# A third-order interaction network on one Trainium2 core: chunk 0's copies, roundings and products in another order, and x's first 32 rows in a transfer of their own

## The chip, the cores and the metric

The kernel runs on one core of one Trainium2 chip. The metric is the time of the device in microseconds (us), the median of several runs; lower is better. A core has five engines that run side by side and meet only at semaphores: TensorE (PE; its weight loads are shown as PEld), VectorE (DVE), ScalarE (ACT), GpSimd (POOL) and SyncE (SP), which here only issues transfers. Each engine takes its own instructions strictly in the order in which the program lists them, so an instruction that waits holds up all that stand behind it on its engine.

## What is computed

x has shape (512, 32, 64): 512 batch rows, 32 fields, 64 embedding columns.

```python
def _cin_layer(W, b, xk, x0):
    return jnp.einsum('ohm,bhd,bmd->bod', W, xk, x0) + b[None, :, None]
h1 = _cin_layer(W1, b1, x0, x0)
h2 = _cin_layer(W2, b2, h1, x0)
h3 = _cin_layer(W3, b3, h2, x0)
stacked = jnp.concatenate([h1, h2, h3], axis=1)
pooled = stacked.sum(axis=2)
return pooled @ W_out + b_out
```

The result is one number for each batch row. W1 is 64x32x32, W2 and W3 are 64x64x32, all float32.

## The kernel before

**The algebra.** Only the sum over units reaches the output, so the weights are folded first: W3 with its output column into 64x32 numbers, W2 with those into a 32x32 form for each field. What is left is a product of pairs of fields of x with folded weights. Pairs are made by matmuls with 0/1 matrices ("rolls"), whose results are squared, or multiplied by x; there are four kinds of such tiles: CC and DD (squares of the two rolled sums) and AC and AD (rolled sum times x). Every tile is split into a rounded part (z_hi) and the rest (z_lo), and the weights likewise (w_hi, w_lo), so that three fast matmuls replace a float32 one.

**The tiling.** The batch is cut into 8 granules of 4 chunks ("quads"); a chunk is a tile of 128 partitions by 1024 columns, 32 chunks in all. For each chunk, in this order or nearly:

- SP copies x's 32 rows of the quad four times into x_rep (rep, line 202) and four kinds of 32 rows (x rounded, its rest, x squared rounded, its rest) into stack (stack_kinds, line 207). The four kinds of a granule are made by ACT and POOL in parts (x_high, square_high, square_full, lines 356 to 364; x_low, sq_low, lines 278 to 287).
- PE makes the rolled sums CC and DD (roll, line 620) in the PSUM tensor sums, and accumulates the output of a chunk in acc (lows, rounded, rest, lines 712 to 726).
- DVE multiplies the sums by x_rep (product, line 505: z of AC, then of AD) and subtracts for the rest of the squares (square_low, line 519).
- ACT squares the sums twice, rounded and whole (squared, line 366), rounds z of AC (ac_high, line 376), and squares the finished accumulator with a bias (uv_out, line 382).
- POOL rounds z of AD (ad_high, line 289) and subtracts for the rest of AC and AD (low_of, line 295).

**What is different at the start.** Before the first chunk the folded weights have to be made. PE folds them (lines 636 to 653), ACT copies them out of PSUM in four banks (q_weights, line 399) while DVE copies the other half (line 541), DVE adds both orders of each pair (both_orders, line 547, and on to line 564; the semaphore is sym_done), and PE turns the sums into the final weights (turn, line 674: first for CC, then for the other three). These are rounded to w_hi by ACT (lines 429 and 431), and DVE subtracts for w_lo (lines 567 and 571). Chunks 0 and 1 don't use stack for their rolls but first_roll (line 656), a matmul on x_rep. Chunk 0 has an order of its own on PE (the branch early, line 743 on), with turn_late (line 688), which makes the last weights (low, beta), in its middle. ACT's and DVE's programs for it are written out by hand (lines 389 to 454 and 529 to 575), and chunks 1 and 2 have exceptions: for them z of AD is rounded not by POOL but by DVE, in a second product that writes z_hi (line 517; argument rounded), and ACT waits for that (ad_hi) before it squares DD, since it overwrites the sums.

**The queues around it.** SP issues W3, W2 and x's first granule (load_x(0), line 223), waits until x is there, then issues rep(0, 0), the load of granule 1, and the rest (lines 226 to 235). In the granules it goes on quad by quad: next_rep (line 242), then next_stack (line 250), whose fourth kind for a new granule waits for POOL's sq_low.

## Time and profile before

| | us |
|---|---|
| median of 3 runs | 267.07 |
| lowest and highest of them | 266.61, 267.28 |
| the profiled execution, its own time | 266.2 |
| its span, first to last instruction | 264.2 |

The views below are all of the one profiled execution, and their times count from the start of its span. "Idle before" is the time for which an engine had nothing to do just before an instruction, followed by what ended it; "issue" means that nothing in the profile shows what it waited for. The time of one instruction is from its start to its end; the next of the same engine can start a little before that end.

### The profile page before, as it was taken

What the parts mean: (1) busy time and instruction counts of PE and PEld (TensorE: products, weight loads), DVE (VectorE), ACT (ScalarE), POOL (GpSimd) and SP (SyncE); (2) the same over time, 40 slices, a digit from 0 to 9 for tenths busy, and PEclk for the clock granted to TensorE, in tenths of its full rate; (3) what the DMA queues carried; (4) which work ended last, traced back from release to release, by engine and by line L of the source; (5) the groups of instructions that cost most, each with busy time, mean ns of one, the idle gap of its engine ahead of it and who ended that gap; (6) DMA issues with size and microseconds to landing.
All of it is one profiled execution on the core that took longest, in us unless ns stands there. A gap on an engine that the chain in (4) does not pass through costs nothing.

```text
span 264.2 us, 4134 instructions
## 1 busy us (share of the span) xinstructions
PE 250.0 (95%) x1318; PEld 205.0 (78%) x1318; DVE 205.0 (78%) x222; ACT 215.6 (82%) x240; POOL 229.2 (87%) x127
## 2 busy tenths in 40 slices
PE   0879969999999999999999999999999999999996
PEld 0857558887888888888888888888888888888885
DVE  0156589868887888888887888789987888888892
ACT  1387868998889988998889888998899888887762
POOL 6458778899989999899989998999989998877880
PEclk9997999999999999999999999999999999999998
DMA  5789894588988987685769677685764576700000
GB/s 141 171 203 215 204 239 97 129 195 194 222 197 202 235 184 160 159 194 127 170 148 214 143 161 174 144 196 128 166 154 110 131 169 159 159 0 2 0 0 0
DMA packets 30415, 39.61 MB, mean 150 GB/s; under 512 B 21424, under 2 KB 21888, under 8 KB 30400
## 3 DMA queue, kind: packets, MB, share of 16 engines
q1 hardware_dynamic: 29408, 38.95, 64.0%
q10 hardware_dynamic: 768, 0.46, 0.7%
q8 instruction: 8, 0.13, 0.2%
q0 software_dynamic: 224, 0.01, 0.1%
q14 instruction: 7, 0.06, 0.1%
HBM read 5.85 MB, written 0.00 MB: 22 GB/s over the span
## 4 chain that ended last, share of the span: by engine, by line
PE 89%; ACT 3%; DVE 3%; issue 2%; DMA 2%; SPq 0%; ACTq 0%
PE acc L721 21%; PE acc L725 21%; PE acc L722 21%; PE sums L626 10%; PE acc L715 5%; PE acc L716 5%; DMA x_all<-W 2%; PE acc L649 1%; PE sums L651 1%; DVE z L512 1%; PE acc L637 1%; PE sums L660 1%; ACT sums L374 1%; PE acc L638 1%; DVE uv_sum L612 1%
## 5 line engine op out<-in xcount | busy, mean ns | idle before, releaser
L297 POOL TENSOR_TENSOR z_lo<-z,z_hi 128x1024 fp32r<-128x1024 f32 x64 | 153.9, 2409 | 18.6 <-ACT z_hi L380 15.9
L521 DVE TENSOR_TENSOR z_lo<-sums,z_hi 128x1024 fp32r<-128x1024 f32 x64 | 78.1, 1220 | 36.3 <-ACT sums L374 35.7
L721 PE MATMUL acc<-z_hi,w_hi 128*128 128x512 f32 x256 | 100.4, 392 | 0.1
L722 PE MATMUL acc<-z_hi,w_lo 128*128 128x512 f32 x256 | 100.1, 391 | 0.0
L373 ACT ACTIVATE z_hi<-sums 128x1024 fp32r<-128x1024 f32 x62 | 63.6, 1026 | 27.1 <-DVE z L512 23.9
L512 DVE TENSOR_TENSOR z<-sums,x_rep 128x1024 f32<-128x1024 f32 x64 | 77.8, 1216 | 2.5 <-PE sums L660 1.4
L725 PE MATMUL acc<-z_lo,w_hi 128*128 128x512 f32 x256 | 79.1, 389 | 0.0
L374 ACT ACTIVATE sums<-sums 128x1024 f32<-128x1024 f32 x62 | 63.3, 1022 | 0.0
L721 PEld LDWEIGHTS acc<-z_hi,w_hi 128*128 128x128 f32 x256 | 48.4, 189 | 10.8 <-ACT z_hi L380 0.6
L722 PEld LDWEIGHTS acc<-z_hi,w_lo 128*128 128x128 f32 x256 | 48.4, 189 | 10.0
L725 PEld LDWEIGHTS acc<-z_lo,w_hi 128*128 128x128 f32 x256 | 48.0, 188 | 10.0
L626 PE MATMUL sums<-stack,rolls 128*128 128x512 f32 x120 | 37.2, 391 | 2.3 <-DVE z_lo L521 2.3
L526 DVE TENSOR_REDUCE uv_sum<-uv 128x1024 f32 (+1 forms) x31 | 37.5, 1209 | 0.0
L386 ACT ACTIVATE uv<-acc,beta 128x1024 f32<-128x1024 f32 x31 | 34.4, 1109 | 0.0
L380 ACT ACTIVATE z_hi<-z 128x1024 fp32r<-128x1024 f32 x32 | 33.6, 1049 | 0.0
L293 POOL CAST z_hi<-z 128x1024 fp32r<-128x1024 f32 x29 | 30.3, 1046 | 0.0
L626 PEld LDWEIGHTS sums<-stack,rolls 128*128 128x128 f32 x120 | 22.1, 188 | 8.1 <-issue 3.6
L715 PE MATMUL acc<-stack,low_hi 128*128 128x512 f32 x64 | 25.0, 391 | 0.0
L716 PE MATMUL acc<-stack,low_lo 128*128 128x512 f32 x64 | 24.9, 389 | 0.0
L286 POOL TENSOR_TENSOR parts<-parts 128x1024 fp32r<-128x1024 f32 x8 | 19.3, 2414 | 3.3 <-issue 3.3
L281 POOL TENSOR_TENSOR parts<-x_all,parts 128x1024 fp32r<-128x1024 f32 x7 | 16.9, 2408 | 0.0
L715 PEld LDWEIGHTS acc<-stack,low_hi 128*128 128x128 f32 x64 | 12.0, 188 | 3.2 <-issue 0.8
(93 smaller groups left out, 138.4 us busy)
## 6 DMA issues: line engine op xcount, KB each, us to landing
x_rep<-x_all SPq DMA_DIRECT2D x128, 128.0 KB, 2.3
stack<-parts SPq DMA_DIRECT2D x128, 128.0 KB, 2.3
x_all<-x SPq DMA_DIRECT2D x8, 512.0 KB, 4.0
x_all<-W SPq DMA_DIRECT2D x4, 256.0 KB, 5.9
z<-W ACTq DMA_DIRECT2D x1, 256.0 KB, 7.1
rolls_f<-rolls_in ACTq DMA_DIRECT2D x2, 64.0 KB, 7.2
turns<-turns_in SPq DMA_DIRECT2D x1, 128.0 KB, 2.8
turns<-turns_in ACTq DMA_DIRECT2D x1, 64.0 KB, 7.0
```

What stands on the lines that cost most here:

```text
L297: nc.gpsimd.tensor_tensor(z_lo[:, s, t, :], z[:, s, t - AC, :], z_hi[:, s, t, :].bitcast(F32), ALU.subtract).then_inc(LO[t], 1)
L373: nc.scalar.activation(z_hi[:, s, t, :], bank, ACT.Square).then_inc(rounded, 1)
L374: nc.scalar.activation(bank, bank, ACT.Square).then_inc(whole, 1)
L512: nc.vector.tensor_tensor(z[:, s, t - AC, :], flat(sums[:, t - AC, :, :]), x_rep[:, ng, :], ALU.mult).then_inc(ac_done if t == AC else ad_ ...
L521: nc.vector.tensor_tensor(z_lo[:, s, t, :], flat(sums[:, t, :, :]), z_hi[:, s, t, :].bitcast(F32), ALU.subtract).then_inc(LO[t], 1)
L526: nc.vector.tensor_reduce(uv_sum[:, g, bass.ds(G * BJ, BJ)], uv[:, s, :].rearrange("p (j d) -> p j d", d=EMB), AX_X, ALU.add).then_inc(sum ...
L626: mm = nc.tensor.matmul(sums[:, t, h, :], rolls[:, t, :], stack[:, g, h * BANK:(h + 1) * BANK], start=True, stop=True)
L715: nc.tensor.matmul(out(h), low_hi[:], cut, start=start, stop=False)
L716: mm = nc.tensor.matmul(out(h), low_lo[:], cut, start=False, stop=False)
L721: nc.tensor.matmul(out(h), w_hi[:, t, :], cut, start=start, stop=False)
L722: nc.tensor.matmul(out(h), w_lo[:, t, :], cut, start=False, stop=False)
L725: return nc.tensor.matmul(out(h), w_hi[:, t, :], z_lo[:, s, t, h * BANK:(h + 1) * BANK], start=False, stop=t == AD)
```

## The change

x's first granule is loaded in two transfers: the first 32 rows, with the semaphore first_x_in, and the other 96, with x0_in. SP issues the copies of the first quad as soon as the 32 rows are there, and waits for the rest only before the copies of the second quad. All other readers of the granule wait for both.

On ACT, the copies for v_rep and rolls leave their places between the four banks of the folded weights and go behind the copy of low; squaring x of granule 1 (square_high(1, 1)) goes there too, from behind the copy of beta. Rounding CC's weights comes before squaring DD. Rounding the other three weights goes from ACT to DVE. The whole square of x of granule 1 comes one chunk earlier. On DVE, chunk 0's AC product comes before the rest of CC's weights. For chunks 1 and 2, z of AD is rounded by POOL as for all others, and the second product of DVE is gone, as are the waits of ACT and SP for it.

```diff
--- before.py
+++ after.py
@@ -145,7 +145,7 @@
         first_ready, rest_ready = sem("first_ready"), sem("rest_ready")
         low_hi_done, low_ready = sem("low_hi_done"), sem("low_ready")
 
-        x0_in, x_in = sem("x0_in"), sem("x_in")
+        first_x_in, x0_in, x_in = sem("first_x_in"), sem("x0_in"), sem("x_in")
         x0_hi_done, x_hi_done, x_lo_done = sem("x0_hi_done"), sem("x_hi_done"), sem("x_lo_done")
         sq_done, sq_hi_done, sq_lo_done = sem("sq_done"), sem("sq_hi_done"), sem("sq_lo_done")
         stack_in = [sem(f"stack_in{g}") for g in range(QUADS)]
@@ -220,11 +220,15 @@
                 sp.dma_start(w3_sb[some, :], w3_dram[:, half * MM:(half + 1) * MM]).then_inc(w3_in[half], 16)
             for half, some in enumerate((up, down)):
                 sp.dma_start(w2_sb[some, :], w2_dram[:, half * MM:(half + 1) * MM]).then_inc(w2_in[half], 16)
-            load_x(0, x0_in)
-            sp.wait_ge(x0_in, 16)
+
+            for some, landed in ((slice(0, FIELDS), first_x_in), (slice(FIELDS, P), x0_in)):
+                sp.dma_start(x_cols(0).rearrange("p (j d) -> p j d", d=EMB)[some], x_dram[0][some]).then_inc(landed, 16)
+            sp.wait_ge(first_x_in, 16)
 
             rep(0, 0)
             load_x(1, x_in)
+            sp.wait_ge(x0_in, 16)
+            sp.nop(nofuse=True)
             rep(0, 1)
             sp.dma_start(turns[:, EXCESS_C:, :].rearrange("p t c -> p (t c)"), turns_in[:, P:]).then_inc(excess_in, 16)
             rep(0, 2)
@@ -242,8 +246,6 @@
                 def next_rep(g):
 
                     sp.wait_ge(ad_done, QUADS * G + g + 1)
-                    if first:
-                        sp.wait_ge(ad_hi, g + 1)
                     sp.nop(nofuse=True)
                     rep(G + 1, g)
 
@@ -286,9 +288,10 @@
                 nc.gpsimd.tensor_tensor(parts[:, slot, 3, :].bitcast(F32R), parts[:, slot, 3, :], parts[:, slot, 2, :],
                                         ALU.subtract).then_inc(sq_lo_done, 1)
 
-            def ad_high(n, s):
+            def ad_high(n, s, first):
                 pool.wait_ge(ad_done, n + 1)
-                pool.wait_ge(used[AD], n - 1)
+                if not first:
+                    pool.wait_ge(used[AD], n - 1)
                 pool.nop(nofuse=True)
                 nc.gpsimd.tensor_copy(z_hi[:, s, AD, :], z[:, s, 1, :]).then_inc(ad_hi, 1)
 
@@ -305,6 +308,7 @@
             for rows_to, rows_from in ((own, own), (more, slice(0, HALF))):
                 widen(rows_to, rows_from, own, own)
                 widen(rows_to, rows_from, more, slice(0, HALF))
+            pool.wait_ge(first_x_in, 16)
             pool.wait_ge(x0_in, 16)
             nc.gpsimd.tensor_copy(parts[:, 0, 0, :].bitcast(F32R), x_cols(0)).then_inc(x0_hi_done, 1)
             pool.wait_ge(x0_hi_done, 1)
@@ -332,8 +336,7 @@
                     if last and g == QUADS - 1:
                         continue
                     low_of(n, s, AC)
-                    if not (first and g < 2):
-                        ad_high(n, s)
+                    ad_high(n, s, first and g == 0)
                     low_of(n, s, AD)
                     if first and g == 1:
                         sq_low(1, 1)
@@ -393,6 +396,7 @@
                 some = slice(at, at + FIELDS)
                 nc.scalar.activation(v_w2[some, 0:FIELDS], acc[FIELDS:UNITS, 1, 0:FIELDS], ACT.Copy).then_inc(v_copied_low, 1)
                 nc.scalar.activation(v_w2[some, FIELDS:WIDE], acc[FIELDS:UNITS, 1, 0:HALF], ACT.Copy).then_inc(v_copied_low, 1)
+            act.wait_ge(first_x_in, 16)
             act.wait_ge(x0_in, 16)
             square_high(0, 0)
 
@@ -410,25 +414,16 @@
             q_weights(0)
             act.wait_ge(mix_in, 16)
             nc.scalar.activation(turns[:, MIX_HALF, :], turns[:, MIX, :], ACT.Copy, scale=0.5).then_inc(half_ready, 1)
-            q_weights(1)
-            act.wait_ge(v_copied, 4)
-            act.wait_ge(v_copied_low, 4)
-            nc.scalar.activation(v_rep[:], v_w2[up, 0:FIELDS].unsqueeze(1).to_broadcast((UNITS, QUADS, FIELDS)), ACT.Copy
-                                 ).then_inc(v_whole, 1)
-            q_weights(2)
-            act.wait_ge(rolls_in_sb, 16)
-            nc.scalar.activation(rolls[up].rearrange("p t c -> p (t c)"), rolls_f[up, 0:2 * P], ACT.Copy).then_inc(rolls_ready, 1)
-            q_weights(3)
+            for bank in range(1, G_BANKS):
+                q_weights(bank)
 
 
             act.wait_ge(c_rolled, 1)
             nc.scalar.activation(z_hi[:, 0, CC, :], flat(sums[:, CC, :, :]), ACT.Square).then_inc(cc_hi, 1)
+            act.wait_ge(first_turned, 1)
+            nc.scalar.activation(w_hi[:, CC, :], acc[:, 3, 0:P], ACT.Copy).then_inc(first_hi, 1)
             act.wait_ge(d_rolled, 1)
             nc.scalar.activation(z_hi[:, 0, DD, :], flat(sums[:, DD, :, :]), ACT.Square).then_inc(dd_hi, 1)
-            act.wait_ge(first_turned, 1)
-            nc.scalar.activation(w_hi[:, CC, :], acc[:, 3, 0:P], ACT.Copy).then_inc(first_hi, 1)
-            act.wait_ge(rest_turned, 1)
-            nc.scalar.activation(flat(w_hi[:, DD:, :]), acc[:, 2, P:], ACT.Copy).then_inc(rest_hi, 1)
             act.wait_ge(ac_done, 1)
             nc.scalar.activation(flat(sums[:, CC, :, :]), flat(sums[:, CC, :, :]), ACT.Square).then_inc(cc_full, 1)
             ac_high(0, 0, True)
@@ -443,6 +438,14 @@
             act.wait_ge(g_copied_low, G_BANKS)
             nc.scalar.activation(low[:, 2:4, :], pair_weights(0, range(0, 1), False).to_broadcast((P, 2, FIELDS)), ACT.Copy
                                  ).then_inc(low_done, 1)
+            act.wait_ge(v_copied, 4)
+            act.wait_ge(v_copied_low, 4)
+            nc.scalar.activation(v_rep[:], v_w2[up, 0:FIELDS].unsqueeze(1).to_broadcast((UNITS, QUADS, FIELDS)), ACT.Copy
+                                 ).then_inc(v_whole, 1)
+            act.wait_ge(rolls_in_sb, 16)
+            nc.scalar.activation(rolls[up].rearrange("p t c -> p (t c)"), rolls_f[up, 0:2 * P], ACT.Copy).then_inc(rolls_ready, 1)
+            act.wait_ge(x_in, 16)
+            square_high(1, 1)
             act.wait_ge(ad_done, 1)
             nc.scalar.activation(z_hi[:, 0, AD, :], z[:, 0, 1, :], ACT.Copy).then_inc(ad_hi, 1)
             nc.scalar.activation(flat(sums[:, DD, :, :]), flat(sums[:, DD, :, :]), ACT.Square).then_inc(dd_full, 1)
@@ -450,8 +453,6 @@
             nc.scalar.activation(low_hi[:], acc[:, 3, 2 * P:3 * P], ACT.Copy).then_inc(low_hi_done, 1)
             nc.scalar.activation(beta[:], acc[:, 3, 3 * P:3 * P + 2], ACT.Copy).then_inc(beta_ready, 1)
             act.wait_ge(beta_ready, 1)
-            act.wait_ge(x_in, 16)
-            square_high(1, 1)
 
             def granule(G, slot, ahead):
                 first, last = isinstance(G, int) and G == 0, isinstance(G, int) and G == GRANULES - 1
@@ -463,15 +464,12 @@
                     if more:
                         squared(n, s, CC, early)
                         ac_high(n, s, early)
-                    if first and g == 1:
+                    if early:
                         square_full(1, 1)
                     if not early:
                         uv_out(c - 1, s, first and g < 3)
                     if g == 3 and ahead:
                         square_full(G + 2, slot)
-                    if first and g < 2:
-
-                        act.wait_ge(ad_hi, n + 1)
                     if more:
                         squared(n, s, DD, early)
                     if g == 2 and ahead:
@@ -494,6 +492,7 @@
             def sum_x(G, g):
 
                 if isinstance(G, int) and G == 0:
+                    dve.wait_ge(first_x_in, 16)
                     dve.wait_ge(x0_in, 16)
                 else:
                     dve.wait_ge(x_in, 16 * G)
@@ -502,7 +501,7 @@
                                         x_all[:, bass.ds(G * COLS + some * EMB * g, some * EMB)].rearrange("p (j d) -> p j d", d=EMB),
                                         AX_X, ALU.add).then_inc(x_summed, 1)
 
-            def product(n, N, ng, s, t, first, rounded=False):
+            def product(n, N, ng, s, t, first):
 
                 dve.wait_ge(c_rolled if t == AC else d_rolled, n + 1)
                 if t == AC:
@@ -511,10 +510,6 @@
                     dve.wait_ge(LO[t], n - 1)
                 nc.vector.tensor_tensor(z[:, s, t - AC, :], flat(sums[:, t - AC, :, :]), x_rep[:, ng, :],
                                         ALU.mult).then_inc(ac_done if t == AC else ad_done, 1)
-                if rounded:
-                    if n > 1:
-                        dve.wait_ge(used[AD], n - 1)
-                    nc.vector.tensor_tensor(z_hi[:, s, AD, :], flat(sums[:, DD, :, :]), x_rep[:, ng, :], ALU.mult).then_inc(ad_hi, 1)
 
             def square_low(n, s, t):
                 dve.wait_ge(cc_full if t == CC else dd_full, n + 1)
@@ -563,10 +558,12 @@
             nc.vector.tensor_tensor(sym[:, 7, 0:wrap], sym[:, 7, 0:wrap], eight[:, BASE:], ALU.subtract).then_inc(sym_done, 1)
             nc.vector.tensor_tensor(sym[:, 7, wrap:], sym[:, 7, wrap:], eight[:, 0:BASE], ALU.subtract).then_inc(sym_done, 1)
 
+            dve.wait_ge(cc_hi, 1)
+            product(0, 0, 0, 0, AC, True)
             dve.wait_ge(first_hi, 1)
             nc.vector.tensor_tensor(w_lo[:, CC, :], acc[:, 3, 0:P], w_hi[:, CC, :].bitcast(F32), ALU.subtract).then_inc(first_ready, 1)
-            dve.wait_ge(cc_hi, 1)
-            product(0, 0, 0, 0, AC, True)
+            dve.wait_ge(rest_turned, 1)
+            nc.vector.tensor_copy(flat(w_hi[:, DD:, :]), acc[:, 2, P:]).then_inc(rest_hi, 1)
             dve.wait_ge(rest_hi, 1)
             nc.vector.tensor_tensor(flat(w_lo[:, DD:, :]), acc[:, 2, P:], flat(w_hi[:, DD:, :]).bitcast(F32),
                                     ALU.subtract).then_inc(rest_ready, 1)
@@ -593,7 +590,7 @@
                                                 ).then_inc(low_ready, 1)
                     if more:
                         square_low(n, ns, CC)
-                        product(n, N, ng, ns, AD, early, first and g < 2)
+                        product(n, N, ng, ns, AD, early)
                     if not early:
                         sum_uv(c - 1, ns, G if g else G - 1, (g + 3) % 4)
                     if not more:
```

## Rows read from the trace of the kernel before

**Rows 1.** Stretches of the span: busy us of each engine, instructions, granted clock, DMA.

```profile
16.30:38.80 22.50, 18.06 (x78) 11.99 (x77) 15.66 (x22) 16.18 (x26) 15.80 (x8) 0.92 0.93 218
38.80:257.00 218.20, 218.20 (x961) 180.12 (x962) 184.18 (x182) 192.29 (x199) 203.00 (x102) 1.00 0.64 147
```

**Rows 2.** The chain of waits, 16 to 39 us: start us, us, what.

```profile
16.33 1.34 issue
17.67 1.14 PE sums L660 x6
...
21.19 1.23 DVE z L512
...
26.11 1.06 PE sums L660 x4
...
28.98 1.06 ACT parts L361
...
33.04 1.22 DVE z L512
34.25 1.14 DVE z_hi L517
...
37.39 1.24 DVE z_lo L521
...
38.76 0.70 PE sums L626 x2
```

**Rows 3.** The timeline of POOL, 24 to 54 us: start us, us, instruction.

```profile
24.49 4.89 POOL L297 TENSOR_TENSOR z_lo<-z,z_hi 128x1024 fp32r<-128x1024 f32 x2 [0.99 <-ACT z_hi L380]
29.34 2.37 POOL L281 TENSOR_TENSOR parts<-x_all,parts 128x1024 fp32r<-128x1024 f32 x1
32.91 2.39 POOL L297 TENSOR_TENSOR z_lo<-z,z_hi 128x1024 fp32r<-128x1024 f32 x1 [1.20 <-ACT z_hi L380]
35.46 2.38 POOL L297 TENSOR_TENSOR z_lo<-z,z_hi 128x1024 fp32r<-128x1024 f32 x1 [0.16 <-DVE z_hi L517]
40.27 4.96 POOL L297 TENSOR_TENSOR z_lo<-z,z_hi 128x1024 fp32r<-128x1024 f32 x2 [2.42 <-ACT z_hi L380]
45.18 2.40 POOL L286 TENSOR_TENSOR parts<-parts 128x1024 fp32r<-128x1024 f32 x1
...
50.71 1.04 POOL L293 CAST z_hi<-z 128x1024 fp32r<-128x1024 f32 x1
51.83 2.41 POOL L297 TENSOR_TENSOR z_lo<-z,z_hi 128x1024 fp32r<-128x1024 f32 x1
```

**Rows 4.** The timeline of all engines around chunk 4's first roll.

```profile
49.96 0.41 PEld L626 LDWEIGHTS sums<-stack,rolls 128*128 128x128 f32 x2
```

**Rows 5.** The page's table of transfers: count, KB each, median us from issue to landing.

```profile
stack<-parts SPq DMA_DIRECT2D x128, 128.0 KB, 2.3
```

**Rows 6.** The timeline of ACT, 14 to 27 us.

```profile
15.97 0.31 ACT L416 ACTIVATE v_rep<-v_w 64x128 f32<-64x128 f32 x1
...
16.88 0.42 ACT L420 ACTIVATE rolls<-rolls_f 64x256 fp32r<-64x256 f32 x1
17.32 0.48 ACT L403 ACTIVATE x_all<-acc 32x384 f32<-32x384 f32 x1
...
25.87 1.06 ACT L447 ACTIVATE z_hi<-z 128x1024 fp32r<-128x1024 f32 x1 [0.91 <-DVE z L512]
```

**Rows 7.** The timeline of DVE, 17 to 23 us.

```profile
19.84 0.16 DVE L564 TENSOR_TENSOR sym<-sym,eight 128x8 f32<-128x8 f32 x1
...
22.32 0.55 DVE L571 TENSOR_TENSOR w_lo<-acc,w_hi 128x384 fp32r<-128x384 f32 x1
```

**Rows 8.** The timeline of SP's queue, 0 to 20 us.

```profile
3.60 0.60 SPq L199 DMA_DIRECT2D x_all<-x  x1
12.45 2.52 SPq L204 DMA_DIRECT2D x_rep<-x_all  x4
```

**Rows 9.** The stretch of the low granted clock, columns as in the first group.

```profile
20.00:23.00 3.00, 2.95 (x10) 2.52 (x11) 1.89 (x3) 2.00 (x4) 2.87 (x2) 0.50 0.89 217
```

## The prediction

> **What bounds the kernel now.** I read the stretches of the span first. From 38.8 to 257 us PE is busy in every microsecond [rows 1], so nothing that other engines gain there can shorten the run: the end is the moment at which PE's unbroken run begins, plus fixed work. From 16.3 to 38.8 PE is busy for 18.06 of 22.50 us, at a mean granted clock of 0.92 [rows 1]. The 4.4 us of idle time, and what the low clock costs, are all that a new order at the start can win.
>
> Then the chain of waits through that stretch, to see what each hole hangs on [rows 2]. PE stands still from 16.33 to 17.67, until x_rep's first copies are there; chunk 0's AC product starts on DVE at 21.19; PE comes to chunk 1's CC roll at 26.11; ACT squares granule 1's x from 28.98 and only then begins chunk 1's squares; DVE makes chunk 1's AD product from 33.04 and a second, rounding one from 34.25; ACT waits for that one before squaring DD, so DVE has DD's rest only at 37.39 to 38.63, and PE starts the DD roll of chunk 2 at 38.76. From there on it doesn't stop.
>
> Last, what would be late next if PE came earlier. The stack of chunk 4 needs a piece that POOL makes at 45.18 to 47.58 [rows 3]; SP copies it, and PE loads the weights of chunk 4's first roll at 49.96 [rows 4], 2.38 us after POOL's end. A copy of that kind lands a median of 2.3 us after its issue [rows 5], so this weight load follows the landing closely already. **PE can't start chunk 4 earlier than POOL's end plus about 2.4 us, so the whole gain is capped by how far POOL's 45.18 moves.** That is the number I work out.
>
> **The change part by part.**
>
> The folded weights. Two ACT copies leave the queue between the banks, 0.31 and 0.42 us long, with the gap to the next instruction (0.44 for the second) some 0.34 and 0.44 [rows 6]. The last bank starts at 17.32 less 0.78 = 16.54. DVE's sums of both orders hang on it and end at 20.00 [rows 7]; they now end at 19.2.
>
> x in two transfers. The load is issued at 3.60, and the first copies out of it go at 12.45 [rows 8]; PE's first roll starts 5.2 us behind that, at 17.67 [rows 2]. How early the 32 rows land no row shows: bounds are 12.45 (no gain) and 12.45 less three quarters of the 8.85 us since the issue, 5.8. As the big weight loads stand ahead in the same queue I take a value near the late end, 11.0. The first roll could then start at 16.2, but PE's folding ends only at 16.33, so: 16.45, and CC's rounded square ends about 2.2 us later (1.14 for the roll, 1.02 for ACT's square), at 18.6. That is before DVE is free at 19.2, so the exact landing doesn't matter up to 11.7; at 12.45 it would cost 0.7. The second transfer is one more issue of 0.60 [rows 8] in a queue that is far ahead of its data; cost between 0 and 0.6, nearest to 0, I take 0.2. Behind the wait for the other 96 rows stand, on SP, the copies for quads 1 to 3; the first quad's four take 2.52 to issue [rows 8], so SP comes to that wait at 13.5, when the rows of before were there, and the later copies go out some 1.4 us earlier than now, load of granule 1 included.
>
> Chunk 0. The AC product now stands ahead of CC's weights on DVE and starts at 19.2 instead of 21.19: 2.0 earlier. ACT's whole square and rounding of AC follow it: the rounding, which today releases POOL at 24.49 [rows 3] and PE's AC matmuls with it, ends at 22.45. DVE's new copy of the three weights has no row; the nearest is the subtraction of the same 128x384 at 0.55 [rows 7], bounds 0.2 (a third of that) to 1.2 (as a product of 1024 columns), value 0.55. DVE: product to 20.35, CC's rest (a third of the columns) to 20.65, copy 20.5 to 21.1, the others' rest to 21.75, against 22.87 before [rows 7]. PE goes through CC's rounded matmuls (four at 0.23, which is 218.20 us by 961 [rows 1], to 21.6), DD's (from 21.8 to 22.7) and is at AC's by 22.75, against 24.45 with POOL's release before. Gain here 1.7, and the roll at 26.11 [rows 2], turn_late and beta move with it.
>
> Chunk 1. ACT no longer has the squaring of x behind beta, 1.06 long and about 1.0 with the overlap of the next [rows 2]: chunk 1's squares start 1.7 + 1.0 = 2.7 earlier, and DVE's AD product with them, at 30.35. The second product, 1.14, is gone from the chain [rows 2]: DD's squares start 3.8 earlier, at 31.6, and so DD's rest on DVE goes from 37.39 to 33.6. PE could start chunk 2's DD roll at 35.0 instead of 38.76; its own earlier work ends about 34.6. The hole of 2 us is nearly closed. On ACT the moved whole square of granule 1's x (of the size of 28.98's, 1.06) falls into the wait for the AD product; the copies v_rep and rolls and square_high, 0.34 + 0.44 + 1.0, fall partly into the 0.91 us that ACT idled ahead of 25.87 [rows 6]: 25.87 less 0.91, less 2.0, plus 1.8, puts z of AD at 24.7, 1.2 earlier.
>
> POOL. Its second subtraction of chunk 0 follows that rounding, so the next piece goes from 29.34 to 28.15 [rows 3]. From there to 45.18 POOL idles 1.20 + 0.16 + 2.42 = 3.78 us [rows 3]; the change puts two roundings of z into it. The like of these are 1.04 long and 1.12 to the next instruction [rows 3]. POOL's own work would let it start chunk 2's AC rest at 28.15 + 2.37 + 2.39 + 1.12 + 2.38 = 36.4; ACT's rounding, which ended the idle time before 40.27, comes 3.8 earlier, at 36.45. The two tie. From 36.45: 2.40 + 1.12 + 2.38 puts the piece for chunk 4 at 42.35 instead of 45.18. **That is 2.8 us; less 0.2 for the split load, 2.6.** PE alone would be ready 3.7 earlier, so about 0.9 us of idle appears at chunk 4's first roll.
>
> Against those casts speaks a rule of the Trainium skill, "GPSIMD Engine Reference", Key points: for elementwise work VectorE is structurally about twice as fast. The row has POOL's rounding at 1.04 us beside DVE's product of the same size at 1.22 [rows 2, 3], so for one input the trace doesn't bear it out; by the rule the sum would be near nothing (rival 4).
>
> SP's two dropped waits, for the roundings of chunks 0 and 1, stand nowhere in the chain [rows 2]; I count nothing for them.
>
> **The sum.** The profiled execution takes 266.2 with a span of 264.2, so 2.0 lies around the span; less 2.6 it would take 263.6. It lies 0.87 below the median of the runs shown, 267.07; I put the gain on the median: **264.5 us**.
>
> **The rivals.**
>
> 1. The clock falls again. After the stretch with the 1.34 us of idle at 16.33 [rows 2] the granted clock was 0.50, the 1.2 GHz level, from 20 to 23 us, though PE was busy for 2.95 of these 3 us [rows 9]. The change takes most of that idle time out and leaves the same matmuls. If the clock holds, the sum above stands. If it falls in the same place, CC's four and DD's first two matmuls take twice their 0.23 us, and AC's start slips by 1.1 of these 1.4 us: gain 1.5, 265.5 us. The Trainium skill, "TensorE: Matmul & The Clock Gate", The HAM clock gate, says that the throttled clock is the default and that activity releases it; the fall in the trace agrees, and it doesn't say which way this stretch will go.
>
> 2. The 32 rows land no earlier, because the queue ahead of them sets the time: the change doesn't do this part. The product then waits for CC's square, 0.7 later: gain 1.9, 265.2 us. For it speaks the 8.85 us from issue to use; against it, that 12.45 is the end of all 128 rows.
>
> 3. The other side: the 96 rows come later than 12.45, held up by the split or by the first copies, which now run beside them. ACT, POOL and then the folded weights all wait for both semaphores, so each us late costs one us on the path; the copies hidden today are not a cover. It decides from 15.05 on (2.6 late), and is slower by over 0.3% from 15.9; at 16.5 it gives 268.5. Against it: they stand in the queue ahead of the copies.
>
> 4. POOL's roundings cost twice a DVE product, 2.44, instead of 1.12. Two of them add 2.6 to POOL's list: gain 0, 267.0 us. Against it stand the casts of 1.04 [rows 3]; one could only be slower beside DVE, and those ran beside DVE too.
>
> **How the numbers follow.** 0.3% is about 0.8 us, what a measurement can tell here. Chances: the forecast 0.54 (gain 2.2 to 3.3), the clock 0.22 (1.2 to 2.0), rows no earlier 0.07 (1.6 to 2.2), late rows 0.07, slow roundings 0.05, and 0.05 for handoffs that eat most of it. Faster is the first three, 0.83; slower 0.07; the rest, 0.10, within 0.3%. The range keeps the first three: from 267.07 - 3.4 = 263.7 (the unknown copy, the landing and the split at their good ends) to 267.07 - 1.2 = 265.9.
>
> **What would show it.** After the change: sums of both orders ending near 19.2; AC product on DVE ahead of CC's weights, near 19.2; PE's chunk 1 CC roll near 24.4; chunk 2's DD roll near 35 with under 0.5 us of idle ahead of it; POOL's square rest for granule 1 starting near 42.4; and a new hole of PE, 0.5 to 1 us, ahead of chunk 4's first roll near 47.4. The prediction is wrong if POOL's piece doesn't move by 2 to 3 us, if that hole is missing (then PE gains up to 3.7), or if PE stops somewhere behind chunk 4.

## The result, and the profile after

| | median us | ratio to the kernel before, in the same comparison | 95% interval |
|---|---|---|---|
| the change, 5 runs (before: 267.28) | 265.07 | 0.9925 | 0.9897 to 0.9953 |
| again, 8 runs (before: 266.97) | 264.65 | 0.9907 | 0.9871 to 0.9943 |
| a third time, 6 runs (before: 267.49) | 264.32 | 0.9895 | 0.9854 to 0.9936 |

The first line is the result: faster by 2.2 us (1.3 to 2.8 by the interval), where 2.6 was forecast. The ratios and intervals are those of each comparison as a whole; they differ a little from the ratio of the two medians. The two others are runs of the same kernel beside the experiments below. The profiled execution of the first took 264.78 us, with a span of 262.9.

The stretches of the span, of the kernel after, with the columns of [rows 1]:

```profile
16.30:38.80 22.50, 20.84 (x139) 14.40 (x136) 17.53 (x28) 18.92 (x31) 17.76 (x11) 1.00 0.94 224
38.80:257.00 218.20, 217.42 (x959) 179.70 (x959) 182.64 (x183) 189.27 (x196) 203.50 (x103) 1.00 0.64 146
```

In the first stretch PE is busy for 20.84 us instead of 18.06, and the mean granted clock is 1.00 instead of 0.92. Part of the busy time is PE's folding of the weights, which here reaches into the stretch: its last matmul starts at 17.86, where before PE was through with it and idle from 16.33. In the second there is a hole of 0.78 us that wasn't there before. Which waits these holes are, the list of PE's waits says (what waited for what, us in total, times, longest):

```profile
PE sums L623 <- DMA stack<-parts: 0.8, 1, 0.8
...
PE acc L718 <- DVE w_lo L564: 0.5, 1, 0.5
...
PE sums L623 <- DVE z_lo L516: 0.5, 1, 0.5
```

The last is all that is left of the 2 us ahead of chunk 2's DD roll. The middle one stands in chunk 0, ahead of its first accumulating matmuls. The first is new: PE waits for the copy that brings POOL's piece to the stack of chunk 4. The chain of waits of the kernel after shows it as the chain's end:

```profile
1.45 6.90 DMA x_all<-W
...
8.48 0.19 PE acc L634
...
21.02 1.23 DVE z L511
...
26.14 1.06 PE sums L657 x4
...
32.12 1.22 DVE z L511
...
34.29 0.57 ACT sums L377
...
38.22 1.42 POOL z_lo L300
...
41.69 2.41 POOL z_lo L300
44.10 2.38 POOL parts L288
46.54 2.52 DMA stack<-parts
49.10 0.73 PE sums L623 x2
```

From 49.10 to the end it is 213.8 us, as from the same roll before (50.18 to 264.2, 214.0): what the change does is over by then. In all 14 profiles of this document that stretch took 213.6 to 214.1 us, so the start of chunk 4's first roll alone tells how the spans differ.

One thing in this chain doesn't belong to the order that was changed. Chunk 1's CC roll stands at 26.14, where it stood before, at 26.11 [rows 2]. But the whole chain began later. The chain of the kernel before, in its first microseconds, which no row above shows:

```profile
1.44 4.74 DMA x_all<-W
6.18 0.14 issue
6.32 0.19 PE acc L637
```

W3's last piece landed 2.2 us later in the execution after, and PE's first matmul stands at 8.48 instead of 6.32. PE's first matmul is called the front below. Everything up to the folded weights hangs on it in the kernel after, so the marks of two executions are better compared against the front, or from one mark to a later one. From the front to chunk 1's CC roll it is 19.73 us before and 17.59 after (by the starts of the rolls themselves, 26.05 and 26.07, which the table below gives too; the chain has them 0.06 later). Even that holds only between like fronts: before, PE's first roll waited for x and not for the front [rows 2], and x didn't come later with W3: the first copies out of it go at 11.49 in the kernel after and at 12.45 before [rows 8]. So these 2.1 us overstate the gain at that roll.

The timeline of POOL of the kernel after, beside [rows 3]:

```profile
34.35 1.03 POOL L296 CAST z_hi<-z 128x1024 fp32r<-128x1024 f32 x1
35.46 2.39 POOL L300 TENSOR_TENSOR z_lo<-z,z_hi 128x1024 fp32r<-128x1024 f32 x1
38.22 2.41 POOL L300 TENSOR_TENSOR z_lo<-z,z_hi 128x1024 fp32r<-128x1024 f32 x1 [0.36 <-ACT z_hi L383]
40.58 1.03 POOL L296 CAST z_hi<-z 128x1024 fp32r<-128x1024 f32 x1
41.69 2.41 POOL L300 TENSOR_TENSOR z_lo<-z,z_hi 128x1024 fp32r<-128x1024 f32 x1
44.06 2.41 POOL L288 TENSOR_TENSOR parts<-parts 128x1024 fp32r<-128x1024 f32 x1
```

The two new roundings are there, 1.03 us each. The piece for chunk 4 starts at 44.06, 1.12 earlier than the 45.18 of before; from the front it is 3.28 less, with the same reservation.

### The profile page after: what moved, and what is told of

It reads as the page before. It is cut to its first block, busy times and chain, and to the rows that moved or that the text cites. A ratio compares the mean times of both kernels' runs of the same rounds, so it can differ in the third digit from the quotient of the medians.

```text
span 262.9 us, 4143 instructions
## 1 busy us (share of the span) xinstructions
PE 248.5 (95%) x1318; PEld 203.9 (78%) x1318; DVE 203.7 (77%) x221; ACT 214.8 (82%) x239; POOL 231.1 (88%) x129
## 4 chain that ended last, share of the span: by engine, by line
PE 85%; DMA 4%; DVE 3%; POOL 3%; ACT 2%; issue 2%; SPq 0%; DVEq 0%; ACTq 0%
PE acc L718 21%; PE acc L719 20%; PE acc L722 20%; PE sums L623 10%; PE acc L712 5%; PE acc L713 5%; DMA x_all<-W 3%; POOL z_lo L300 1%; PE acc L646 1%; DMA stack<-parts 1%; DVE z L511 1%; ACT sums L377 1%; PE sums L648 1%; POOL parts L288 1%; PE acc L634 1%
## 5 line engine op out<-in xcount | busy, mean ns | idle before, releaser
L296 POOL CAST z_hi<-z 128x1024 fp32r<-128x1024 f32 x31 | 32.4, 1044 | 0.0
```

## The experiments

The marks of the profiled execution of each, in us from the span's start; the clock is the mean granted clock of that execution.

| kernel | span | clock | front: PE's first matmul | chunk 0's AC product | chunk 1's CC roll | chunk 2's DD roll | POOL's piece | chunk 4's first roll |
|---|---|---|---|---|---|---|---|---|
| before | 264.2 | 0.990 | 6.32 | 21.19 | 26.05 | 38.76 | 45.18 | 50.18 |
| after | 262.9 | 1.000 | 8.48 | 21.02 | 26.07 | 36.72 | 44.06 | 49.10 |
| after, again | 262.7 | 1.000 | 8.63 | 21.07 | 26.07 | 36.72 | 44.07 | 48.92 |
| after, third | 262.1 | 1.000 | 7.95 | 20.57 | 25.60 | 36.25 | 43.59 | 48.35 |
| before, again | 267.1 | 0.981 | 6.56 | 22.82 | 27.68 | 40.41 | 46.79 | 53.46 |
| no split | 264.5 | 0.984 | 7.07 | 20.94 | 28.04 | 38.68 | 46.02 | 50.76 |
| split only | 265.2 | 0.986 | 6.44 | 20.57 | 27.02 | 39.73 | 46.15 | 51.15 |
| chunk 1 only | 264.4 | 0.985 | 6.98 | 23.04 | 27.89 | 38.53 | 45.88 | 50.61 |
| POOL rounds, nothing else | 264.5 | 1.000 | 8.51 | 22.21 | 27.07 | 38.67 | 46.01 | 50.74 |
| chunk 0 only | 262.8 | 0.999 | 6.61 | 19.65 | 24.67 | 37.39 | 43.79 | 48.85 |
| copies between the banks | 264.0 | 0.987 | 6.36 | 20.81 | 27.37 | 38.02 | 45.36 | 50.27 |
| weights first | 261.3 | 1.000 | 6.64 | 19.93 | 24.78 | 35.43 | 42.77 | 47.52 |
| piece earlier, first set | 262.1 | 0.996 | 8.62 | 21.30 | 26.32 | 36.97 | 38.08 | 48.42 |
| piece earlier, second set | 262.1 | 1.000 | 8.77 | 21.29 | 26.31 | 36.96 | 38.08 | 48.42 |

**Chunk 1 and 2's part alone**, on the kernel before: POOL rounds z of AD, DVE's second product is gone, granule 1's x is squared earlier.

```diff
...
-                    if not (first and g < 2):
-                        ad_high(n, s)
+                    ad_high(n, s, first and g == 0)
...
+            act.wait_ge(x_in, 16)
+            square_high(1, 1)
             act.wait_ge(ad_done, 1)
...
-                    if first and g == 1:
+                    if early:
                         square_full(1, 1)
...
-                    if first and g < 2:
-
-                        act.wait_ge(ad_hi, n + 1)
...
```

> The kernel before with the edits to chunks 1 and 2 alone: POOL rounds z of AD, DVE's second product and the waits for it are gone, and both squares of granule 1's x move. By the prediction's terms chunk 1's squares come 1.0 us earlier and DD's another 1.1; POOL's square rest for granule 1 then starts at 44.0 instead of 45.18: gain 1.2 us, ratio 0.994 to 0.997. Rival (the gain is chunk 0's order): under 0.4 us, ratio over 0.9985.

Measured: 265.32 us, 0.993 (0.9898 to 0.9962), 1.65 us in medians, a little more than the 1.2 expected. The marks in its profile, with chunk 1's CC roll at 27.89:

```profile
38.53 0.69 PE L617 MATMUL sums<-stack,rolls 128*128 128x512 f32 x2 [0.46 <-DVE z_lo L512]
45.88 2.41 POOL L284 TENSOR_TENSOR parts<-parts 128x1024 fp32r<-128x1024 f32 x1
50.61 0.73 PE L617 MATMUL sums<-stack,rolls 128*128 128x512 f32 x2 [0.46 <-DMA stack<-parts]
```

Chunk 4's first roll in the kernel before, with no idle time ahead of it:

```profile
50.18 0.62 PE L626 MATMUL sums<-stack,rolls 128*128 128x512 f32 x2
```

Chunk 2's DD roll comes 10.64 after chunk 1's CC roll and POOL's piece 17.99, where before these were 12.71 and 19.13: 2.1 for PE, 1.14 for POOL. The same 1.14 (within 0.01) stands in every profile that has this part and leaves the piece in its place. Chunk 4's first roll follows the CC roll by 22.72 instead of 24.13, so 1.41 of PE's 2.1 is left there. In the medians of its set it carries most of the gain.

**POOL rounds, and nothing else is moved**: the same without the two squares of granule 1.

```diff
...
-                    if not (first and g < 2):
-                        ad_high(n, s)
+                    ad_high(n, s, first and g == 0)
...
-                if rounded:
...
-                    nc.vector.tensor_tensor(z_hi[:, s, AD, :], flat(sums[:, DD, :, :]), x_rep[:, ng, :], ALU.mult).then_inc(ad_hi, 1)
...
```

> The kernel before with POOL rounding z of AD for chunks 1 and 2 and nothing else (both squares of granule 1's x stay where they were). By the prediction's terms the chain loses DVE's second product (1.14 us) but POOL's list gets a rounding of 1.12 between its two subtractions for chunk 2, ahead of the square rest for granule 1: that starts at 44.9 instead of 45.18, a gain of 0.2 to 0.4 us, ratio 0.998 to 0.9995, with a hole of PE of 0.8 us ahead of chunk 4. Rival (POOL doesn't cap): gain 1.1, ratio 0.996.

Measured: 266.02 us, 0.9955 (0.9923 to 0.9986). POOL's timeline in this kernel:

```profile
36.28 1.04 POOL L292 CAST z_hi<-z 128x1024 fp32r<-128x1024 f32 x1
37.40 2.38 POOL L296 TENSOR_TENSOR z_lo<-z,z_hi 128x1024 fp32r<-128x1024 f32 x1
40.17 2.41 POOL L296 TENSOR_TENSOR z_lo<-z,z_hi 128x1024 fp32r<-128x1024 f32 x1 [0.39 <-ACT z_hi L378]
42.52 1.04 POOL L292 CAST z_hi<-z 128x1024 fp32r<-128x1024 f32 x1
43.65 2.41 POOL L296 TENSOR_TENSOR z_lo<-z,z_hi 128x1024 fp32r<-128x1024 f32 x1
46.01 2.41 POOL L284 TENSOR_TENSOR parts<-parts 128x1024 fp32r<-128x1024 f32 x1
```

and PE's, at chunk 4's first roll:

```profile
50.74 0.73 PE L617 MATMUL sums<-stack,rolls 128*128 128x512 f32 x2 [0.48 <-DMA stack<-parts]
```

PE's DD roll comes 11.60 behind the CC roll, 1.11 earlier than before. POOL's piece comes 18.94 behind it, only 0.19 earlier: the cast of 1.04 takes POOL's time as it frees DVE's. Chunk 4's first roll comes 23.67 behind the CC roll instead of 24.13: 0.46 of PE's 1.11 is left. The rest is lost again between the DD roll and this one, 0.48 of it as the wait for the stack. So PE alone being earlier is given back in the main at chunk 4, and POOL's piece sets the end. The 0.27 by which PE gained more than POOL is how much closer the roll follows the piece: 4.73 us instead of 5.00. The gain in the medians, 1.5 us (0.4 to 2.1), is more than expected and nearer to what the rival says. The clock accounts for some of it: the kernel before has full falls in its set and this one none. Among runs with a mean clock of 0.996 or more, of all sets, it is 0.6 us (265.92 in 8 of 12 runs, beside 266.54).

**Chunk 0's part alone**: the change with the edits of chunks 1 and 2 undone.

```diff
...
-                    ad_high(n, s, first and g == 0)
+                    if not (first and g < 2):
+                        ad_high(n, s)
...
+                    if first and g < 2:
+
+                        act.wait_ge(ad_hi, n + 1)
...
```

> The changed kernel with the edits to chunks 1 and 2 undone: split load, copies out of the banks, the AC product first and DVE's rounding of the three weights stay. By the prediction's terms chunk 1's roll comes 1.7 us earlier and nothing else changes: gain 1.5 to 1.7 us, ratio 0.9935 to 0.9945. Rival (as in the first profile of the changed kernel, where that roll came no earlier, 26.14 against 26.11): 0 to 0.6 us, ratio 0.998 to 1.000. Between: the clock falls less often, 0.6 to 1.2 us.

Measured: 266.42 us, 0.9968 (0.9933 to 1.0003), 0.55 us in medians: a miss. In its profile, though, the marks are near those forecast:

```profile
19.65 1.23 DVE L516 TENSOR_TENSOR z<-sums,x_rep 128x1024 f32<-128x1024 f32 x1
24.67 1.13 PE L666 MATMUL sums<-x_rep,rolls_f 32*128 32x512 f32 x4
```

The first is the AC product, the second chunk 1's CC roll. That roll and POOL's piece are 1.38 and 1.39 earlier than before, with a front 0.29 later: 1.7. The profiled execution took 264.78, as little as any of the 12 runs; half of them took over 266.4, at mean clocks of 0.984 to 0.999. So these marks stand for the good end, and a fall of the clock isn't all that the other runs have. No profile shows one of them.

**Copies between the banks**: the change with v_rep and rolls copied where they were.

```diff
...
-            for bank in range(1, G_BANKS):
-                q_weights(bank)
+            q_weights(1)
...
+            q_weights(2)
...
+            q_weights(3)
...
```

> The changed kernel with the copies v_rep and rolls back between the banks of the folded weights on ACT. By the prediction's term the last bank comes 0.78 us later and the time rises by 0.6 to 0.8 us against the changed kernel run beside it. Rival: where PE's folding ends late (18.1 us in the first profile, 0.34 us after ACT was free), the copies fit in the gaps, and where it ends early the last bank waits; on average 0 to 0.4 us.

Measured: 265.11 us, 0.9914 (0.9883 to 0.9944), beside 0.9907 for the change in the same comparison: no difference that can be told (0.46 us in medians). The stretches of its profile:

```profile
15.75:19.10 3.35, 2.35 (x26) 0.93 (x20) 1.15 (x4) 3.18 (x12) 1.84 (x2) 1.00 0.94 232
19.20:25.90 6.70, 5.83 (x17) 4.70 (x18) 6.28 (x12) 5.16 (x9) 4.99 (x3) 0.50 0.85 210
```

The granted clock is at 0.50, the 1.2 GHz level, for 6.70 us. Chunk 1's CC roll comes at 27.37, 6.56 us behind the AC product at 20.81.

**Weights first**: the change with chunk 0's old order, CC's weights ahead of the AC product on DVE, and ACT rounding the other three.

```diff
...
+            dve.wait_ge(first_hi, 1)
+            nc.vector.tensor_tensor(w_lo[:, CC, :], acc[:, 3, 0:P], w_hi[:, CC, :].bitcast(F32), ALU.subtract).then_inc(first_ready, 1)
             dve.wait_ge(cc_hi, 1)
             product(0, 0, 0, 0, AC, True)
-            dve.wait_ge(first_hi, 1)
-            nc.vector.tensor_tensor(w_lo[:, CC, :], acc[:, 3, 0:P], w_hi[:, CC, :].bitcast(F32), ALU.subtract).then_inc(first_ready, 1)
-            dve.wait_ge(rest_turned, 1)
-            nc.vector.tensor_copy(flat(w_hi[:, DD:, :]), acc[:, 2, P:]).then_inc(rest_hi, 1)
...
```

> The changed kernel with chunk 0's weights and product in the old order on ACT and DVE: CC's rounded weights behind both squares, the three others' rounding on ACT, the AC product behind CC's rest. By the prediction's terms the AC product waits for ACT's two squares and CC's weights, 0.8 to 1.2 us later with an early front: 0.6 to 1.0 us slower than the changed kernel. Rival (a late front hides it, since the product waits for the sums of both orders anyway): under 0.3 us.

Measured: 264.38 us, 0.9887 (0.9845 to 0.9928), beside 0.9895 for the change in the same comparison: not the 0.6 to 1.0 us slower that was expected. The timeline of DVE in it:

```profile
19.53 0.16 DVE L561 TENSOR_TENSOR sym<-sym,eight 128x8 f32<-128x8 f32 x1
19.73 0.29 DVE L564 TENSOR_TENSOR w_lo<-acc,w_hi 128x128 fp32r<-128x128 f32 x1
19.93 1.21 DVE L513 TENSOR_TENSOR z<-sums,x_rep 128x1024 f32<-128x1024 f32 x1
```

and its stretch to set beside that of the kernel with the copies between the banks:

```profile
19.20:25.90 6.70, 5.76 (x25) 3.43 (x25) 4.80 (x8) 5.54 (x12) 5.77 (x3) 1.00 0.87 212
```

Two things follow. CC's weights cost the product 0.20 us, so the order of the two is worth next to nothing. And with a front only 0.28 later than that kernel's and the clock at 1.00, the CC roll comes at 24.78 instead of 27.37: PE gets through 25 matmul records in these 6.70 us instead of 17. Not all of that is the clock. The AC product already started 0.88 earlier (19.93 beside 20.81); from the product to the roll it is 4.85 us here and 6.56 there.

**No split**: the change with granule 0 in one transfer.

```diff
-            for some, landed in ((slice(0, FIELDS), first_x_in), (slice(FIELDS, P), x0_in)):
-                sp.dma_start(x_cols(0).rearrange("p (j d) -> p j d", d=EMB)[some], x_dram[0][some]).then_inc(landed, 16)
-            sp.wait_ge(first_x_in, 16)
+            load_x(0, x0_in)
+            sp.wait_ge(x0_in, 16)
...
```

> The changed kernel with x's first granule in one load again and SP waiting for all of it. Theory A: the first copies of x_rep go 1 us later, PE's first roll is then bound by them or by the folding, whichever is later; it costs 0 to 0.6 us, time 265.1 to 265.7. Theory B: W3 lands at 6.2 again and the time falls to 264.0 to 264.5.

Measured: 264.94 us, 0.9895 (0.9863 to 0.9928). The change wasn't run beside it, but its own three ratios are no better. The AC product waits for ACT's square of CC in its profile:

```profile
20.94 1.23 DVE L505 TENSOR_TENSOR z<-sums,x_rep 128x1024 f32<-128x1024 f32 x1 [0.95 <-ACT z_hi L417]
```

That is 13.87 us behind the front, where it was 13.04 in the kernel with chunk 0's part alone. Then the clock fell here too (0.50 from 20.4 to 27.1), and the CC roll comes 7.10 behind the product.

**Split only**, on the kernel before: the same lines the other way.

```diff
-            load_x(0, x0_in)
-            sp.wait_ge(x0_in, 16)
+            for some, landed in ((slice(0, FIELDS), first_x_in), (slice(FIELDS, P), x0_in)):
+                sp.dma_start(x_cols(0).rearrange("p (j d) -> p j d", d=EMB)[some], x_dram[0][some]).then_inc(landed, 16)
+            sp.wait_ge(first_x_in, 16)
...
```

> The kernel before with the split load and its waits alone. Theory A: a gain of 0 to 0.6 us, ratio 0.998 to 1.000, since DVE's sums of both orders and not the first roll hold up chunk 0. Theory B: PE's first matmul at about 8.4 and 0.8 to 1.2 us slower, ratio 1.003 to 1.005.

Measured: 266.76 us, 0.9972 (0.9943 to 1.0001), with an early front, 6.44. The first roll does come earlier, at 16.13 instead of 17.67 [rows 2], and the AC product at 20.57; but in that execution the clock fell behind it (0.50 from 19.2 to 25.9), and the CC roll came at 27.02, a microsecond later than before.

**The kernel before, once more**, for a second profile.

> The kernel before, unchanged, for a second profile. In the first profile of it PE's first matmul came at 6.32 us, in the profile of the changed kernel at 8.48, because the last piece of W3 landed 2.1 us later. Theory A (the moment at which W3 lands varies from execution to execution, whatever the kernel): PE's first matmul lies anywhere from 6.3 to 8.5 here too, and the span is 264.2 plus about 0.8 times the lateness against 6.3, so up to 265.9. Theory B (the second load of x delays W3): first matmul at 6.3 within 0.3, span 264.2 within 0.3.

Measured: one run, 268.91 us, with an early front (6.56) and a span of 267.1, longer than either theory has it. Its stretches:

```profile
17.80:24.70 6.90, 5.95 (x20) 3.75 (x21) 3.91 (x9) 3.47 (x7) 3.33 (x2) 0.51 0.99 245
...
37.00:40.40 3.40, 1.34 (x6) 0.79 (x6) 2.70 (x4) 3.35 (x4) 2.38 (x1) 1.00 1.09 274
...
41.70:45.10 3.40, 3.40 (x10) 2.63 (x9) 3.40 (x4) 2.77 (x4) 3.04 (x2) 0.50 0.45 102
```

Here the clock fell for 6.9 us in chunk 0 instead of some 3 [rows 9], and fell a second time, behind the hole ahead of chunk 2's DD roll, when PE had been busy for 1.34 of 3.40 us.

**The change, twice more**, beside the second and the third set:

> The changed kernel, unchanged, beside the three parts below, and for a second profile. In its first profile W3 landed late (PE's first matmul at 8.48 us) and the clock never fell. Theory A (the front varies by itself): ratio to before 0.988 to 0.994; PE's first matmul anywhere from 6.3 to 8.6; POOL's square rest for granule 1 ends just 2.4 us ahead of PE's weight load for chunk 4 whatever the front does. Theory B (the split delays W3): first matmul near 8.5 again.

> The changed kernel once more, as the measure for the three beside it. Ratio to before 0.990 to 0.993. If the front lands early and the clock holds in the profiled execution, PE's chunk 1 CC roll comes near 24.5 us and POOL's square rest for granule 1 near 42.5 to 43; if the front is late (first matmul near 8.5) they come near 26.1 and 44.1.

Measured: the second and third lines of the first table. Both profiles repeat the first: a late front (8.63, 7.95), a clock of 1.000, and the wait for the stack at chunk 4 (0.6 and 0.5 us). A late front here is what theory B expects, but the four other kernels with the split have an early one.

**The piece earlier**: the change with POOL's square rest for granule 1 one quad earlier. Twice, in two sets.

```diff
-                    if first and g == 1:
+                    if first and g == 0:
                         sq_low(1, 1)
```

> The changed kernel with POOL's rest of granule 1's squares one chunk earlier, behind its subtractions for chunk 1. If POOL's list caps the gain (the step of the prediction), the 0.78 us hole of PE ahead of chunk 4's first roll closes, and the time falls by 0.6 to 0.8 us against the changed kernel, to about 264.4, ratio to before 0.989 to 0.990. Rival: PE then stops elsewhere, since POOL's AC and AD rests of chunk 2 come 2.4 us later; ratio stays at 0.992 and a hole appears in chunk 2 (43 to 48 us).

> The changed kernel with POOL's rest of granule 1's squares one chunk earlier, side by side with the changed kernel this time. If POOL's list caps the gain, 0.6 to 1.0 us faster than the changed kernel, the hole ahead of chunk 4's first roll gone. Rival: within 0.3 us of it.

Measured: 263.89 us, 0.9859 (0.9821 to 0.9897), where the change wasn't run beside it; then 264.25 us, 0.9896 (0.9854 to 0.9937), beside 264.32 and 0.9895 for the change. POOL's timeline in the second:

```profile
35.73 2.40 POOL L300 TENSOR_TENSOR z_lo<-z,z_hi 128x1024 fp32r<-128x1024 f32 x1
38.08 2.41 POOL L288 TENSOR_TENSOR parts<-parts 128x1024 fp32r<-128x1024 f32 x1
40.44 2.40 POOL L300 TENSOR_TENSOR z_lo<-z,z_hi 128x1024 fp32r<-128x1024 f32 x1
```

and PE's, at chunk 4's first roll, now with no idle time ahead of it:

```profile
47.96 0.62 PE L722 MATMUL acc<-z_lo,w_hi 128*128 128x512 f32 x2
48.42 0.61 PE L623 MATMUL sums<-stack,rolls 128*128 128x512 f32 x2
```

From chunk 1's CC roll to this one it is 22.11 us (22.10 in the first set), beside 22.75 to 23.03 in the three profiles of the change. So the hole was POOL's piece, and this edit closes it. Whether its 0.6 to 0.9 us reach the time of other runs isn't settled: the side-by-side medians differ by 0.07, as the rival has it.

## Why the prediction was right, step by step

The median, 265.07 us, lies inside the forecast range. One of the prediction's own signs failed, though: POOL's piece was to move by 2 to 3 us, and in the three profiles of the change it starts 1.1 to 1.6 us earlier (44.06, 44.07 and 43.59 instead of 45.18), with spans 1.3 to 2.1 us shorter. All three have a late front, which no step of the prediction has. The weights-first kernel, with an early one, has the piece at 42.77, 2.4 us earlier. That the medians still differ by 2.2 us is in part luck: the sum was made from one profile of before, a run faster than its median (266.2 beside 267.07), and the change's runs have none of the full falls of the clock that are in the runs of before.

**What sets the end: right, with 0.3 us of play.** The gain at chunk 4 follows POOL's piece and not PE. The kernel in which POOL alone rounds shows it (1.11 for PE at the DD roll, 0.19 for POOL, 0.46 left at chunk 4's first roll), and so does the hole at chunk 4, forecast at 0.9 and 0.78, 0.6 and 0.5 in the three profiles of the change. The prediction took PE's weight load before to follow the landing closely already. From POOL's start to PE's roll it was 5.00 us then, and 4.73 to 5.04 where PE waits for the stack, so up to 0.27 more than POOL's gain can get through.

**Chunks 1 and 2: right.** Of the forecast 2.8 at POOL's piece, 1.7 came from chunk 0 and so 1.1 from here; it was 1.14 in every profile with this part, and 1.1 to 1.4 at chunk 4's first roll. The casts cost 1.03 to 1.06, so rival 4 is out. By the Trainium skill, "GPSIMD Engine Reference", Key points, they would have cost about twice a DVE instruction; its section 4.1, Engine selection, limits that to operations with two inputs, and the traces agree with the section: 1.03 for the cast, 2.41 for POOL's subtractions beside DVE's 1.21 to 1.24.

**The folded weights and the split: right as marks, not seen in the time.** DVE's sums of both orders end 7.54 us behind ACT's first square of x before (12.46 to 20.00) and 7.53 or 7.54 in the four other profiles without a late front that have the copies between the banks; they end 6.66 and 6.65 behind it where the copies are moved and the front is 6.61 and 6.64 (chunk 0 alone, weights first). That is 0.88, forecast 0.78. But in the kernel without the split, with a front of 7.07, ACT waits 0.61 for PE's folding ahead of the last bank, and it is 7.42: a front half a microsecond later, with x no later, takes most of this gain away. The first roll of the early kernels with a split stands at 16.13 to 16.56, forecast 16.45. But taking either part out of the change made no difference that the runs can tell (0.9895 without the split, 0.9914 with the copies between the banks). With a late front, as in the profiles of the change, the last matmul of the folding starts at 17.86, x is long there, and the split has nothing to give. SP's queue of the kernel after shows the first copies out of the 32 rows:

```profile
11.49 2.62 SPq L204 DMA_DIRECT2D x_rep<-x_all  x4
```

They go at 11.49 where they went at 12.45 [rows 8]; the forecast took 11.0 for the landing, and up to 11.7 it was not to matter. In seven of the nine profiles with the split they go at 11.04 to 11.69. In the two others (the change again, and the second one with the piece earlier) they go at 12.59 and 12.35, so there the condition of rival 2 came true; with their late fronts it cost nothing. What it can cost the kernel without the split shows: its product waits 0.95 for CC's square and comes 0.83 later behind the front, where rival 2 has 0.7. The other 96 rows came later with the split: where ACT waited for them, its first square of x starts at 12.79 to 13.29, and at 12.46 to 13.08 with one load. That is far from the 15.05 at which rival 3 begins.

**Chunk 0: the marks right, the cause wrong, the size in the time not settled.** The product was to start at 19.2 and the CC roll near 24.4. With a front 0.29 later, the kernel with chunk 0's part alone has 19.65 and 24.67. DVE's copy of the weights, bounded between 0.2 and 1.2, took 0.55. But the text gave the gain to the product's place "ahead of CC's weights", and the kernel with the weights first has 19.93 and 24.78: the product's order is worth 0.1 to 0.3, not 2.0. What had held the product before was the late first roll and ACT behind it, as the chain of before shows between the first roll and the product:

```profile
18.84 1.02 ACT z_hi L425
19.86 0.91 ACT z_hi L427
20.77 0.18 ACT w_hi L429
20.98 0.06 DVE w_lo L567
```

At the CC roll this part wins 1.4 us by the start of the span and 1.7 by the front, if both profiles have an early one. With late fronts it is less: in two profiles with fronts of 8.51 and 8.48 the CC roll stands 18.56 behind the front with chunk 0's old order (POOL rounds, nothing else) and 17.59 with the new, 1.0, and 0.4 of that already stands at PE's first roll. In the medians of chunk 0's part alone it is 0.55 (from nothing to 1.8). **So this is the term that was too large for the kernel as it ran: 1.7, where the profiles with the late front that all three of the change have show 1.0 at most, and 1.0 + 1.1 = 2.1 is close to the 2.2 measured.** That sum mixes profiles and medians, and no run without a profile shows its front, so it is an account that fits, not a proof. The medians of the two parts, each alone, add up as well (0.55 + 1.65 = 2.2, beside 2.3 for the change in the same set), with another share for each. The runs whose mean clock was 0.996 or more agree with the whole: 266.54 for before (26 of 67 runs), 264.49 for the change (11 of 19), 2.05 apart.

The low clock in the profile of before [rows 9] isn't what makes the 1.7. From the product to the CC roll it is 4.86 us there, and 4.86 in POOL's rounding alone, whose clock never fell: in the old order the chain runs in these microseconds through DVE and ACT, and PE comes into it at 24.46, when the clock is back.

**Rival 1: the price was too small.** The fall of the clock was priced at 1.1 us. Where it came in full, it took some 6.7 us of chunk 0 at half the clock. In the new order the chain goes through PE's matmuls right behind the product, and from the product to the CC roll it was 6.56 us with the copies between the banks and 7.10 without the split, beside 5.00 to 5.05 in the profiles of that order whose clock held: 1.5 and 2.1. With the split alone it was 6.45 beside 4.86, 1.6. The forecast was helped by the change's own runs being spared: none of its 19 had a mean clock of 0.987 or less, where the kernel before had 21 of 67, with a median of 269.05. Which of its edits spares it, the runs don't settle: with the split alone it was 4 of 12, without the split 2 of 6, with the copies between the banks 2 of 12, with chunk 0's part alone 1 of 12, with chunk 1's part alone 3 of 12, with the piece earlier 1 of 12, with the weights first 0 of 8, and with POOL's rounding alone, which has none of chunk 0's edits, 0 of 12. That closing the hole ahead of chunk 2 also takes away the second fall seen in the repeat of before is argued from that one profile: runs at 0.981 or less are 12 of 67 for before and 1 of 12 for the split alone, and none where the hole is closed; but chunk 0's part alone, which leaves the hole open, has none in 12 either.

**The front** wasn't in the prediction at all. It is late in all five profiles that load x as the change does and have its programs in full or with the piece earlier, and in one other (POOL's rounding alone, one transfer); it is early in the four other kernels with the split. So the split doesn't make it late; whether it is chance or something in the program before W3 stays open. Five of five beside one of nine speaks against chance. It costs less than its length: 1.8 later at the front was 1.3 later at the CC roll (8.48 and 26.07 beside 6.64 and 24.78). Had the profiles of the change had the early front with the clock held, the weights-first kernel says what they would show: POOL's piece at 42.77 and the chunk 4 roll at 47.52, forecast 42.35 and 47.4 with a front 0.32 earlier, and a time of 263.15, beside the 263.6 forecast for a profiled execution.

## What to carry to other kernels

Where one engine runs without a gap to the end, follow each early stage to what it hands over, and take the smallest of the gains: here PE came 2.1 us earlier at chunk 2, POOL's piece 1.1, and 1.1 to 1.4 got through. Before two profiles are compared, count marks from the load that releases them and not from the span's start, and see that it is the same load in both. Read the granted clock of both, and look whether a fall lies on the chain: 3 us at half the clock cost nothing behind the product of the kernel before, and falls of some 6.7 us cost 1.5 to 2.1 us in three kernels where PE's matmuls were on it. An edit that only puts two instructions of one engine the other way round was worth about what the first of them takes, 0.2 us here, however late the second one had stood.

## What the runs showed of the hardware

- The same first loads, issued at the same 0.75 us, let PE start at 6.32 to 8.77 us; the last piece of W3 took 4.74 us in one profile and 6.90 in another.
- The granted clock fell to the 1.2 GHz level in chunk 0 in some executions and not in others of nearly the same work: PE was busy for 2.35 of 3.35 us ahead of a fall of 6.7 us in the kernel with the copies between the banks. In the two profiles of the kernel before it fell once and twice, and its runs beside the experiments went from 265.74 to 269.73 us at mean clocks of 0.978 to 1.000. The Trainium skill, "TensorE: Matmul & The Clock Gate", The HAM clock gate, calls the throttled clock the default that activity releases; the falls behind stretches with idle time agree. No run here shows what decides between two such executions.
- At half the clock PE's matmuls of 128x512 followed each other after 0.43 us (the kernel with the copies between the banks, in its chain of waits) instead of 0.23. What a fall costs hangs on the chain: nothing from the product to the CC roll where ACT was on it (4.86 us with the fall and without), 1.5 to 2.1 us where PE was.
- POOL's cast of 128x1024 took 1.03 to 1.06 us, its subtraction of two such tiles 2.35 to 2.42.
